# Another order of each engine's work within a tile, and the waits that named the old order

### What does this kernel compute?

```python
mod = (silu(c) @ wmod).reshape(4, 6, 1, 256)
sa, ca, ga, sb, cb, gb = (mod[:, i] for i in range(6))
ga, gb = (sign(g) * maximum(abs(g), 0.25) for g in (ga, gb))
h = layernorm(x) * (1 + ca) + sa
q, k, v = split(h @ qkv_w + qkv_b)                 # 16 heads of 16
# local: a query sees the keys at distance 1 to 128 behind it
local = softmax(where(allowed, q @ k.T * 16 ** -0.5, NEG)) @ v
# remote: 64 latent tokens, each the mean of 16 tokens, 4 heads of 16; earlier chunks only
pooled = h.reshape(4, 64, 16, 256).mean(2)
rq, (rk, rv) = h @ rq_w + rq_b, split(pooled @ rkv_w + rkv_b)
remote = (softmax(where(earlier, rq @ rk.T * 16 ** -0.5, NEG)) @ rv) @ rout_w + rout_b
gate = sigmoid(local @ gl_w + remote @ gr_w)
x = x + ga * ((gate * local + (1 - gate) * remote) @ out_w + out_b)
h = layernorm(x) * (1 + cb) + sb
x = x + gb * (layernorm(h) * ln_g + ln_b)
```

### What was edited?

Five engines' streams are touched. In each `slot` of TensorE, ScalarE, VectorE and GpSimd the calls are put in another order. The instructions themselves stay. Waits that meant "the last of a group" named the member that the old order did last; they now name the new last one: the last transposed scores are those of pair 6, the last product with v is that of group 0, and the last row maxima are those of group 4. The wait for the loaded stack, the wait for oT and a mask's wait for its exponentials, which rested on which member came first, now stand on each member that could be the first (or on both).

```diff
--- before.py
+++ after.py
@@ -29,6 +29,9 @@
 WIN = P + QG
 S_HEADS = ((0, 3), (3, 6), (6, 9), (9, 12), (12, 14), (14, 16))
 NS = len(S_HEADS)
+
+
+LAST_ST, LAST_PV, LAST_MAX = 6, 0, 4
 EPS = 1e-5
 BIG = -1.0e9
 
@@ -359,7 +362,7 @@
 
                 half = r[1] % 2
                 pair = pair_of(r)
-                wait_apart(sp, (terms_stored[half], halves(r, 16)), (st_psum[NP - 1], done(back(r, 7 if half else 3))))
+                wait_apart(sp, (terms_stored[half], halves(r, 16)), (st_psum[LAST_ST], done(back(r, 7 if half else 3))))
                 n = pair[1] % NB
                 for i in range(NTERM):
                     if half:
@@ -440,7 +443,7 @@
             def mask(t, g):
 
 
-                wait_apart(pool, (exp_done[2 * g + 1], done(t)))
+                wait_apart(pool, (exp_done[2 * g], done(t)), (exp_done[2 * g + 1], done(t)))
                 own = pr[:, 4 * g:4 * g + 4, 1, :]
                 ins = pool.affine_select(out=own, in_=own, compare_op=ALU.is_ge, fill=0.0, base=-1,
                                          pattern=[[0, 4], [1, P]], channel_multiplier=-1)
@@ -489,27 +492,26 @@
             def slot(t, stages):
                 a, r, m, c, d = back(t, -LEAD), back(t, -2), back(t, 1), back(t, 2), back(t, 3)
                 A, Q, T, C, D = ("A" in stages, "Q" in stages, "T" in stages, "C" in stages, "D" in stages)
-                if D:
-                    add_u(d)
+                if Q:
+                    res1(r)
                 if A:
                     rstd1(a)
                 if Q:
-                    res1(r)
+                    part3(r)
                 if D:
-                    rstd2_of(d)
-                if Q:
-                    part3(r)
-                if T:
-                    mask(m, 0)
+                    add_u(d)
                 if C:
                     add_bias(c)
                     difference(c)
-                if T:
+                if D:
+                    rstd2_of(d)
+                if T:
+                    mask(m, 0)
                     mask(m, 1)
+                    mask(m, 2)
                 if D:
                     rstd3_of(d)
                 if T:
-                    mask(m, 2)
                     mask(m, 3)
 
             pool.wait_ge(su_pool, SP_ZERO)
@@ -580,7 +582,7 @@
             def shift(t):
 
                 act.wait_ge(mT_psum, done(t))
-                act.wait_ge(st_psum[NP - 1], done(back(t, 4)))
+                act.wait_ge(st_psum[LAST_ST], done(back(t, 4)))
                 act.activation(q_of(t)[KS:KS + H, :, :], p_qkv[KS:KS + H, 0:P // 2].bitcast(BF16).unsqueeze(1).to_broadcast([H, H, P]),
                                ACT.Copy).then_inc(shift_ready, 1)
 
@@ -596,7 +598,7 @@
 
             def out_t(t):
 
-                act.wait_ge(pv_psum[NG - 1], done(t))
+                act.wait_ge(pv_psum[LAST_PV], done(t))
                 act.wait_ge(o_psum, done(back(t, 1)))
                 act.activation(oT[:, :], p_pv[:, :], ACT.Copy).then_inc(oT_ready, 1)
 
@@ -641,39 +643,37 @@
             def slot(t, stages):
                 a, r, m, c = back(t, -LEAD), back(t, -2), back(t, 1), back(t, 2)
                 A, Q, S, T, C = ("A" in stages, "Q" in stages, "S" in stages, "T" in stages, "C" in stages)
+                if Q:
+                    part1(r)
                 if C:
                     out_t(c)
-                if T:
-                    shift(m)
-                if Q:
-                    part1(r)
-                if T:
-                    lat_oT(m)
-                    exps(m, 0)
                 if Q:
                     part2(r)
                 if T:
-                    exps(m, 1)
+                    shift(m)
+                    lat_oT(m)
                 if S:
                     lat_exp(t)
                 if T:
+                    exps(m, 1)
+                    exps(m, 0)
+                if A:
+                    modulated(a)
+                if T:
                     exps(m, 2)
                     exps(m, 3)
-                if A:
-                    modulated(a)
-                if T:
-                    exps(m, 4)
                 if C:
                     gate_tanh(c)
                 if T:
+                    remote(m)
                     exps(m, 5)
-                    remote(m)
+                    exps(m, 4)
+                    exps(m, 7)
                     exps(m, 6)
-                    exps(m, 7)
+                if C:
+                    mixed_t(c)
                 if S:
                     lat_pT(t)
-                if C:
-                    mixed_t(c)
 
             act.wait_ge(su_dve, SU_MODT)
             act.wait_ge(su_pool, SP_ZERO)
@@ -759,7 +759,7 @@
 
             def scores(t, i):
 
-                if i == 0 and t[1] % 2 == 0:
+                if i < 2 and t[1] % 2 == 0:
                     for half in range(2):
                         pe.wait_ge(stack_loaded[half], halves(back(t, -half), 16 * NTERM))
                 pe.wait_ge(s_max[(i - 2) % NS], done(t if i >= 2 else back(t, 1)))
@@ -788,8 +788,7 @@
                 ins.then_inc(s_psum[i], 1)
 
             def max_t(t):
-                pe.wait_ge(s_max[NS - 2], done(t))
-                pe.wait_ge(s_max[NS - 1], done(t))
+                pe.wait_ge(s_max[LAST_MAX], done(t))
 
                 pe.wait_ge(qk_copied, done(back(t, -3)))
                 if isinstance(t[0], int):
@@ -813,9 +812,7 @@
             def sum_v(t, g):
 
                 pe.wait_ge(masked[g], done(t))
-                if g == 0:
-
-                    pe.wait_ge(oT_ready, done(back(t, 1)))
+                pe.wait_ge(oT_ready, done(back(t, 1)))
                 n = t[1]
                 for a in range(0 if n % NB else 1, 2):
                     for j in range(4):
@@ -902,58 +899,55 @@
                 if T:
                     max_t(m)
                 if S:
+                    scores(t, 1)
                     scores(t, 0)
                     lat_scores(t)
                 if T:
                     lat_out_t(m)
                 if S:
-                    scores(t, 1)
+                    scores(t, 3)
                 if K:
                     project_v(k)
+                if T:
+                    scores_t(m, 1)
+                if C:
+                    out_tokens(c)
                 if T:
                     scores_t(m, 0)
                 if S:
                     scores(t, 2)
-                if T:
-                    scores_t(m, 1)
-                if C:
-                    out_tokens(c)
-                if S:
-                    scores(t, 3)
-                if T:
-                    lat_remote(m)
-                    scores_t(m, 2)
-                    scores_t(m, 3)
-                if S:
-                    scores(t, 4)
                 if A:
                     ln_t(a)
                 if T:
-                    sum_v(m, 0)
+                    lat_remote(m)
                 if S:
                     scores(t, 5)
                 if T:
-                    scores_t(m, 4)
-                    scores_t(m, 5)
+                    scores_t(m, 3)
+                    scores_t(m, 2)
                 if K:
                     project_lat(k)
                 if T:
-                    scores_t(m, 6)
-                if T:
-                    scores_t(m, 7)
+                    scores_t(m, 5)
+                    scores_t(m, 4)
                 if PR:
                     project_half(h)
+                if T:
+                    scores_t(m, 7)
+                    scores_t(m, 6)
+                if S:
+                    lat_p_t(t)
+                    scores(t, 4)
                 if C:
                     mixed_t(c)
-                if S:
-                    lat_p_t(t)
+                if T:
+                    sum_v(m, 1)
                 if C:
                     project_out(c)
                 if T:
-                    sum_v(m, 1)
+                    sum_v(m, 3)
                     sum_v(m, 2)
-                    sum_v(m, 3)
-
+                    sum_v(m, 0)
 
             pe.wait_ge(su_dve, SU_MODT)
             slot((0, -4), "A")
@@ -1126,7 +1120,7 @@
             def copy_v(t):
 
                 dve.wait_ge(v_psum, done(t))
-                dve.wait_ge(pv_psum[NG - 1], done(back(t, 3)))
+                dve.wait_ge(pv_psum[LAST_PV], done(back(t, 3)))
                 dve.tensor_tensor(vp[:, t[1] % RING, :, 0:HD + 1], heads(p_qkv[:, 0:H * (HD + 1)], HD + 1), bv[:, :, :],
                                   ALU.add).then_inc(v_copied, 1)
 
@@ -1262,71 +1256,70 @@
                                         "C" in stages, "D" in stages)
                 if A:
                     bn1(a)
+                if K:
+                    pool_tokens(k)
                 if D:
                     bn2(d)
                 if A:
                     moments1(a)
+                    add_eps1(a)
+                if S:
+                    maxima(t, 1)
+                    lat_max(t)
```

(89 more changed lines are left out.)

### Where does the old version spend its time?

The page is one execution under the profiler, slowest core; times in us unless marked ns, Lnnn a source line. Parts: engine busy times, 40 slices in busy tenths (PEclk is TensorE's granted clock), DMA queues, the critical chain, the costliest instruction groups (busy, mean ns, idle before and its releaser), DMA issues. The chain is left out here.

```text
span 727.2 us, 21665 instructions
## 1 busy us (share of the span) xinstructions
PE 532.0 (73%) x7351; PEld 397.0 (55%) x7351; DVE 444.5 (61%) x1268; ACT 363.3 (50%) x897; POOL 384.8 (53%) x552
## 2 busy tenths in 40 slices
PE   2650478788887787788887787888877778888862
PEld 2330355666665556566665556666656556666641
DVE  5351177757665577666654577676655776666654
ACT  1211156656555556665654465565555565665550
POOL 3221065656555556556554556565654566565563
PEclk9955599999999999999998999999998999999996
DMA  7249434434435081706053443444260717071430
GB/s 230 79 177 235 67 67 73 66 69 74 75 60 90 24 119 36 110 31 118 31 88 41 72 76 74 74 70 79 54 95 25 113 35 117 31 111 38 82 45 22
DMA packets 98207, 57.72 MB, mean 79 GB/s; under 512 B 9108, under 2 KB 96300, under 8 KB 98092
## 3 DMA queue, kind: packets, MB, share of 16 engines
q1 hardware_dynamic: 95228, 54.94, 40.3%
q10 hardware_dynamic: 2864, 1.31, 0.7%
HBM read 38.64 MB, written 17.59 MB: 77 GB/s over the span
## 5 line engine op out<-in xcount | busy, mean ns | idle before, releaser
L1170 DVE TENSOR_REDUCE mtok<-p_x 128x3 bf16<-128x480 f32 (+3 forms) x192 | 113.4, 591 | 108.9 <-issue 55.7
L593 ACT ACTIVATE pr<-p_y 128x512 f32<-128x512 f32 x232 | 132.2, 604 | 32.8 <-PE p_y L809 32.8
L455 POOL TENSOR_TENSOR rstd<-ve,half 128x1 f32<-128x1 f32 x106 | 64.1, 605 | 106.8 <-DVE ve L1091 106.4
L808 PE MATMUL p_y<-qst,kst 112*128 112x128 bf16 x464 | 72.4, 223 | 48.9 <-ACT pr L593 46.9
L730 PE MATMUL p_qkv<-hT,wqk 128*128 128x256 f32 x280 | 92.1, 487 | 1.0 <-ACT hT L562 0.9
L445 POOL TENSOR_SCALAR_AFFINE_SELECT pr<-pr 128x512 f32<-128x512 f32 x132 | 87.5, 664 | 3.7 <-ACT pr L593 3.7
L809 PE MATMUL p_y<-qst,kst 112*128 112x128 bf16 x528 | 79.0, 221 | 6.0 <-ACT pr L595 6.0
L430 POOL TENSOR_TENSOR qkf<-qkf,terms 128x512 f32<-128x512 f32 x34 | 39.3, 1155 | 82.5 <-ACT terms L572 82.5
L449 POOL TENSOR_SCALAR_AFFINE_SELECT pr<-pr 128x512 f32<-128x512 f32 x116 | 81.3, 700 | 0.0
L808 PEld LDWEIGHTS p_y<-qst,kst 112*128 112x128 bf16 x464 | 43.4, 98 | 64.7 <-issue 51.5
L730 PEld LDWEIGHTS p_qkv<-hT,wqk 128*128 128x128 f32 x280 | 63.6, 238 | 13.3 <-ACT hT L562 1.3
(11 more groups left out here) (146 smaller groups left out, 1156.6 us busy)
## 6 DMA issues: line engine op xcount, KB each, us to landing
qst<-scr_q SPq DMA_DIRECT2D x102, 128.0 KB, 4.9
kst<-scr_k SPq DMA_DIRECT2D x102, 128.0 KB, 4.3
scr_q<-terms SPq DMA_DIRECT2D x17, 384.0 KB, 2.9
scr_k<-terms SPq DMA_DIRECT2D x17, 384.0 KB, 2.8
out_y<-y SPq DMA_DIRECT2D x32, 128.0 KB, 1.7
x_all<-in_x SPq DMA_DIRECT2D x1, 3072.0 KB, 17.3
pr<-in_wmod SPq DMA_DIRECT2D x1, 1024.0 KB, 10.1
x_all<-in_x SPq DMA_DIRECT2D x1, 768.0 KB, 5.0
```

Source lines behind the costliest of these rows:

```text
L455: pool.tensor_tensor(rstd_[:, :], ve_[:, :], half[:, :], ALU.pow).then_inc(s_rstd, 1)
L593: act.activation(pr[:, 2 * i:2 * i + 2, :, :], src, ACT.Exp).then_inc(exp_done[i], 1)
L808: pe.matmul(p_y[i % 2][:, at:at + P], kst[0:KS + H, h, (n - 1) % NB, :], q, start=True, stop=True)
L1170: dve.tensor_reduce(mtok[:, KS + h0:KS + h1], p_x[i % 2][:, 0:(h1 - h0) * w].rearrange("p (h n) -> p h n", n=w), AX_X, ALU.max, negate=Tru ...
```

### How fast was the old version?

| | before |
|---|---|
| median of 3 runs (lowest to highest) | 733.73 us (728.38 to 739.91) |
| the profiled execution, own time | 729.22 us |
| its span | 727.2 us |
| mean granted TensorE clock | 0.911 |
| TensorE matmul busy | 532.0 us (73%) |
| TensorE weight load busy | 397.0 us (55%) |
| VectorE busy | 444.5 us (61%) |
| ScalarE busy | 363.3 us (50%) |
| GpSimd busy | 384.8 us (53%) |
| DMA, mean rate | 79 GB/s |

### What was expected?

The prediction took TensorE to set the loop's pace, busy 80 of 100 us, with gains only from its waits. From 733.7 us it took 40 (exponentials) and 11 (mixT) and added 10 (shift, masks): about 692 us, range 660 to 724.

### Faster or slower?

The kernel now needs 12.8% less time.

The kernel after takes 639.36 us (median of four runs, 633.06 to 643.25) against 736.82 us for the kernel before in the same comparison (728.38 to 740.13). The ratio is 0.872 with a 95% interval of 0.858 to 0.886, a gain of some 97 us. The ratio is taken over the fast runs alone (of the kernel after 633.06, 638.63 and 640.09 us), so it isn't quite the quotient of the two medians. The forecast was 692 us with a range of 660 to 724, so the direction was right and the size was not.

What follows compares the result with a forecast made beforehand.

Steps and rivals of the forecast that it cites:

- this chain: Exponentials late behind the gate's tanh, which waits for dif and local; TensorE's wait for them nearly gone, minus 40 us.
- no instruction is removed, so the time can only come out of those waits: In the loop, TensorE's idle fifth is waiting, about 3.8 us per tile of 19.1 us; gains come only from there.
- the sum: Whole kernel: 733.7 - 40 - 11 + 10 = about 692 us.
- The term of mixT: Output projection's wait for ScalarE's copy of mixT, scaled 25 us; one product with v covers 0.35 us per tile, minus 11 us.
- The 10 us set against the gain: v projection waiting for the later shift, and last masks with less matmul work to hide behind: plus 10 us together.
- The rival: Ring through maxima, shift, exponentials, masks returns the waits at products with v: 750 us; 0.07 for slower by over 2%.

### Why was the prediction wrong in size?

**The main cause of the measured outcome** is one late operand that held three engines in line. Before, VectorE formed local behind two instructions of the second norm, GpSimd's difference waited for it, ScalarE stood 61.9 us over 31 slots at the tanh of the gate, and the exponentials behind the tanh left TensorE idle for 50.3 us. With that one call of VectorE moved forward and all else as before, the kernel took 681.3 us for 735.2 us, 53.8 of the 97 us. With this chain put back in the kernel after, it took 674.5 us for 639.4 us. The prediction named this chain and its cause rightly and put 40 us on it, where the trace had 50.3 us of this wait before and none after. It scaled only the larger of the two groups of that wait and left out the other (6 us), and it took the larger as nearly gone where it went whole.

**The step that failed: "no instruction is removed, so the time can only come out of those waits".** The matmul busy time was taken as fixed, and it fell by 26.8 us, from 532.0 to 505.2 us, for the same 7351 matmuls. This is the largest term that the sum lacked. About 15 us of it is the clock, by an estimate from the busy time and the granted clock of each half microsecond: the loop had 61 us at the lower clock before and 31 us after. The clearest place is behind the wait for the exponentials. There the granted clock went from 1.00 to 0.50 in 14 of the slots, and the q and k projection then took 3.0 to 3.6 us instead of 1.97 us. With local formed early and nothing else moved, no slow projection was left; with the copy of mixT early and one product with v ahead of the output projection, and nothing else moved, all 14 were.

That wait isn't the cause of the whole fall, though. With local early alone the lower clock came at other places, 38 us of it, and the matmuls were busy for 524.7 us, only 7.3 us less. The large fall came with the last moves of the order: 522.9 and 524.9 us in the two kernels nearest to the full change, 505.2 us in the full change. With local put back late in the kernel after, the busy time stayed at 504.4 us. Why the last moves have this effect stays open.

**The term of mixT was mis-sized.** The output projection waited about 0.8 us in each slot for ScalarE's copy of mixT. The prediction let one product with v cover 0.35 us of it and put 11 us on this. The trace lost 24.9 us there, and this part alone was worth 23.2 us (711.95 for 735.16 us). Two sizes were wrong. One product with v takes 0.63 us in most slots, so 0.35 us was too little. And ScalarE's side was overlooked: mixT is now copied ahead of lpT, which takes 0.28 to 0.38 us. The two together cover the whole wait; they weren't tried apart.

**The 10 us set against the gain had the right size by luck.** The prediction put it on the v projection, which waits for ScalarE's shift, and on the last masks. The v projection's wait did not grow (20.6 to 20.9 us), and no wait for the masks appeared. Instead the wait for the stacked q and k, which come back from HBM, grew from 2.6 to 11.0 us, and that at the head of each pass of the loop from 9.7 to 12.2 us. A likely reason for the first is that shorter slots leave less time for the way through HBM; doing the split of q and k earlier in the slot took such a wait from 25.3 to 3.1 us.

**The sum added terms that don't add by themselves.** In the order of before, local early was worth 53.8 us and the mixT part 23.2 us, yet both together 50.2 us. The third norm's power on GpSimd waited 2.53 us for its variance with the last masks behind it, and TensorE waited 22 us for those. The loop also had more time at the lower clock, 55 us against 38 us with local early alone. With mask 2, the third of GpSimd's four masks, moved ahead of the power that kernel took 665.7 us for 685.0 us, and with q and k also split at the slot's head 654.3 us. The prediction feared that the waits taken out at the tanh would come back at the products with v, through the new order. It was the old order that brought them back, once local was early and mixT covered, and the change moved the masks and the split as well. So the full change could pay for both waits. About 15 us of its gain, between 654 and 639 us, isn't assigned to any move.

**The rival did not come about.** By it, waits at the products with v would have taken the kernel to 750 us; after the change the list of TensorE's waits has no such row.

### What carries over to other kernels?

When a stream-ordered engine idles at a small instruction, ask what stands in line behind it: here a tanh of 0.23 us and a power of 0.55 us each held the work that TensorE needed. Moving the producer of the tanh's operand forward was worth 54 us, and moving a mask ahead of the power 19 us. Take the waits out one at a time and read the trace in between, since the next one may be hidden by the last (22 us for masks came up from 0.7 us when the wait for mixT was covered). Don't take the busy time of the same matmuls as fixed between two orders: it fell by 26.8 us here, a quarter of the gain, and about 15 us of that by the granted clock. Then check the total as well as the place where it shows best: with local early alone the slow projections were all gone, 19 us in their group, and the total fell by 7 us.

### What did the runs show of the hardware?

A wait alone doesn't tell whether the clock falls. Before, 14 slots with a wait of some 1.6 us ahead of the projection had a granted clock of 0.50 behind it, and the other slots of the same loop, with the same wait, had 1.00 (at 442 us the projection took 1.97 us, after 1.64 us idle just ahead). The kernel after with local put back late had 0.8 to 1.4 us idle at the same place and only 15 us in its loop at the lower clock, fewer than any other kernel here, though its TensorE was idle for 16.5% of the loop, about as it was in the kernel before with only the copy of mixT early and one product ahead of the output projection (16.2%), which had 61 us. Its waits ahead of the projection were shorter than the 1.6 us before, but the one slot of it with a slow projection (3.23 us) had 1.36 us idle ahead, as others had with 1.97 us. What sets the difference wasn't settled. The Trainium skill (TensorE: Matmul & The Clock Gate, Part 1: The HAM clock gate) states that the gate's window runs free of the kernel, so that the same code meets it at different points. The two kinds of slot in one loop would fit that, but no run here shows where a window begins; the difference between those two kernels was not tested against it.
